# First attention of a two-layer gated block: context products cut into quarters, output rows and query blocks moved to other steps

## The diff under test

The context product is made in quarters of 128 columns: the first in step 2, the second in step 3, the last two after the steps. The output rows of the batch before are spread over the steps as 3, 3, 1 and 1 blocks where they were 2, 2, 2 and 2. VectorE turns the last query blocks at the end of their own batch, after `updated_stats`, and GpSimd divides the last queries before it makes the tail of the next `x`, not after.

```diff
@@ GpSimd
-                for u in range(3):
+                for u in range(4):
                     divide_queries(b, u)
                 if b + 1 < NB:
                     tail_of(b + 1, xh, xn[:], "x")
-                divide_queries(b, 3)
-                if b + 1 < NB:
                     tail_of(b + 1, ch, cx[:], "c")
@@ TensorE
-            def contexts(b, columns, done):
-
+            def contexts(b, j):
+
+                pe.wait_ge(S["kt_copied"], 4 * b + j + 1)
+                columns = slice(j * P, (j + 1) * P)
                 for t in range(NT):
                     mm = pe.matmul(acc_ps[:, 0, columns], ct[:, t, :], kt[:, t, columns], start=t == 0,
                                    stop=t == NT - 1)
-                if done:
+                if j == HT - 1:
                     mm.then_inc(S["g_mm"], 1)
+
+            out_tiles = ((0, 1, 2), (3, 4, 5), (6,), (7,))
...
                         if i == 0:
                             pe.wait_ge(S["g_copied"], b)
                             pe.wait_ge(S["m_biased"], b)
+                        for t in out_tiles[i]:
+                            if t == 4:
+                                wait(pe, S["o_copied"], 2 * (b - 1))
+                            out_rows(b - 1, t)
+                            if t == 1 and b >= 2:
+                                pe.wait_ge(S["ct_copied"], b + 1)
+                                turn_out(b - 2)
+                    if i >= 2:
                         if i == 2:
-                            wait(pe, S["o_copied"], 2 * (b - 1))
-                        out_rows(b - 1, 2 * i)
-                        if i == 0 and b >= 2:
-                            pe.wait_ge(S["ct_copied"], b + 1)
-                            turn_out(b - 2)
-                        out_rows(b - 1, 2 * i + 1)
+                            wait(pe, S["o_copied"], 2 * b - 1)
+                        contexts(b, i - 2)
                 pe.wait_ge(S["kt_copied"], 4 * b + 3)
                 turn_keys(b, 3)
-                wait(pe, S["o_copied"], 2 * b - 1)
-                contexts(b, slice(0, 3 * P), False)
-                pe.wait_ge(S["kt_copied"], 4 * b + 4)
-                contexts(b, slice(3 * P, 4 * P), True)
+                contexts(b, 2)
+                contexts(b, 3)
                 pe.wait_ge(S["g_copied"], b + 1)
@@ VectorE
                     if i >= 1:
                         turn_blocks(b, i - 1)
-                    elif b >= 1:
-                        turn_blocks(b - 1, 3)
                     sum_queries(b, i)
                 if b >= 2:
                     updated_stats(dve, env, b - 2, S, env["mv2"])
+                turn_blocks(b, 3)
                 if b == 1:
...
-            turn_blocks(NB - 1, 3)
             update(NB - 2)
```

## The computation

```python
qh = jnp.einsum('bcn,oc->bon', q, Wq).reshape(b, HEADS, DIM_HEAD, -1)   # q = layernorm(x)
kh = jnp.einsum('bcn,oc->bon', k, Wk).reshape(b, HEADS, DIM_HEAD, -1)   # k = v = context
vh = jnp.einsum('bcn,oc->bon', v, Wv).reshape(b, HEADS, DIM_HEAD, -1)
qh = jax.nn.softmax(qh, axis=-2) * SCALE
kh = jax.nn.softmax(kh, axis=-1)
context = jnp.einsum('bhdn,bhen->bhde', kh, vh)
out = jnp.einsum('bhde,bhdn->bhen', context, qh)
out = out.reshape(b, HIDDEN, -1)                                        # HIDDEN = 8 * 64
out = jnp.einsum('bcn,oc->bon', out, Wo) + bo[None, :, None]
norm = jnp.maximum(jnp.sqrt(jnp.sum(out * out, axis=1, keepdims=True)), 1e-12)
return out / norm * g * np.sqrt(DIM)
...
x = x + jnp.tanh(g_xattn[0]) * _L0_xattn_ref(_layernorm(x, axis=-1), ctx_4096, ctx_4096, ...)
```

## The kernel as it stood

| | |
|---|---|
| time, median of three | 1755.54 us |
| the profiled execution's own time | 1753.44 us |
| its span | 1751.7 us |
| TensorE (PE) busy, whole kernel | 1608.9 us, 92% |
| VectorE (DVE) busy | 1265.9 us, 72% |
| ScalarE (ACT) busy | 1025.0 us, 59% |
| GpSimd (POOL) busy | 791.8 us, 45% |
| granted TensorE clock, mean | 0.986 of full speed |
| one batch of the first attention, start to start | 36.88 us |

### One profiled run, no edit

How to read it: one execution, slowest core, us unless ns; L and a number is a source line. 1 busy time by engine, 2 the same in 40 slices (tenths; PEclk the granted TensorE clock), 3 DMA queues, 4 the chain that set the end, 5 groups by cost and what they waited for, 6 DMA issues and landing times. The chain is left out here.

```text
span 1751.7 us, 25796 instructions
## 1 busy us (share of the span) xinstructions
PE 1608.9 (92%) x9515; PEld 1389.8 (79%) x9515; DVE 1265.9 (72%) x1657; ACT 1025.0 (59%) x1620; POOL 791.8 (45%) x413
## 2 busy tenths in 40 slices
PE   4899989989998979999899999999999999689999
PEld 3777777777777767888689899899998999677887
DVE  3777888868888746777666887787887787566552
ACT  5676677676676532433477777777777777441000
POOL 2344334444333330000177888878877787610000
PEclk9999999999999989999899999999999999899999
DMA  8322232322323322333165666666756665703332
GB/s 284 80 78 61 64 82 71 87 60 61 82 64 91 122 66 83 97 96 96 38 128 136 146 141 144 141 135 149 149 137 133 134 145 146 220 24 96 96 96 72
DMA packets 146785, 189.64 MB, mean 108 GB/s; under 512 B 23408, under 2 KB 114672, under 8 KB 146672
## 3 DMA queue, kind: packets, MB, share of 16 engines
q1 hardware_dynamic: 146672, 188.17, 43.0%
HBM read 64.31 MB, written 8.45 MB: 42 GB/s over the span
## 5 line engine op out<-in xcount | busy, mean ns | idle before, releaser
L1297 POOL TENSOR_TENSOR x_pt_l<-x_pt_land,x_pt_h 128x1024 fp32r<-128x1024 f32 x128 | 304.9, 2404 | 125.3 <-ACT x_pt_h L1477 125.3
L1361 PE MATMUL acc<-x_pt_h,x_v_h 128*128 128x256 f32 x1024 | 290.6, 284 | 0.9 <-POOL x_v_l L1292 0.6
L1361 PE MATMUL acc<-x_pt_h,x_v_l 128*128 128x256 f32 x1024 | 291.1, 284 | 0.0
L1361 PE MATMUL acc<-x_pt_l,x_v_h 128*128 128x256 f32 x1024 | 290.2, 283 | 0.0
L320 POOL TENSOR_TENSOR a_qs<-a_qs,a_qrec 128x1024 f32<-128x1024 f32 x64 | 121.8, 1903 | 226.8 <-DVE a_qrec L597 226.8
L1361 PEld LDWEIGHTS acc<-x_pt_h,x_v_h 128*128 128x128 f32 x1024 | 193.6, 189 | 4.0 <-POOL x_v_l L1292 1.1
L1361 PEld LDWEIGHTS acc<-x_pt_l,x_v_h 128*128 128x128 f32 x1024 | 193.1, 189 | 2.6
L1361 PEld LDWEIGHTS acc<-x_pt_h,x_v_l 128*128 128x128 f32 x1024 | 193.5, 189 | 0.0
L1477 ACT ACTIVATE x_pt_h<-x_pt_land 128x1024 fp32r<-128x1024 f32 x128 | 128.3, 1050 | 84.0 <-PE acc L1361 57.0
L1556 DVE TENSOR_REDUCE x_smax<-work 128x1 f32<-128x1024 f32 x128 | 153.5, 1219 | 16.9 <-PE work L41 12.9
L1562 DVE STREAM_TRANSPOSE x_p<-x_p 128x1024 f32<-128x1024 f32 x128 | 156.5, 1237 | 10.0 <-ACT x_p L1470 2.9
(11 more groups left out here) (273 smaller groups left out, 4285.8 us busy)
## 6 DMA issues: line engine op xcount, KB each, us to landing
x_pt_land<-x_p SPq DMA_DIRECT2D x256, 256.0 KB, 4.9
a_qt<-a_qb SPq DMA_DIRECT2D x256, 128.0 KB, 2.7
f_lands<-f_blocks SPq DMA_DIRECT2D x112, 128.0 KB, 2.7
stage<-in_ctx SPq DMA_DIRECT2D x17, 512.0 KB, 4.0
X<-in_x SPq DMA_DIRECT2D x16, 512.0 KB, 11.2
w_rows<-in_L_ffn_W SPq DMA_DIRECT2D x16, 512.0 KB, 6.8
x_kn_f<-in_ctx SPq DMA_DIRECT2D x16, 512.0 KB, 6.3
x_rcp_all<-sums SPq DMA_DIRECT2D x64, 128.0 KB, 3.8
```

Of the source, the lines that this page charges most:

```text
L1297: pool.tensor_tensor(pt_l[h % 3][:, t], pt_land[h % 3][:, t], f32(pt_h[h % 2][:, t]), ALU.subtract).then_inc(S["pt_tail"], 1)
L1361: mm = pe.matmul(out, w[:, k, e, :], moving(x, k), start=k == 0 and e == 0 and n == 0, stop=k == NT - 1 and e == 1 and n == 2)
```

## On the chip

New time over old: 1.0067, so slower.

The changed kernel takes 1767.41 us (median of 8 runs, 1759.31 to 1775.77) against 1755.59 us (median of 8 runs of the kernel before). The ratio is 1.0067, with a 95% interval of 1.0044 to 1.0089: it is slower by 0.4% to 0.9%. The time lies outside the predicted range and on the other side.

The account below looks back on a forecast made before the run. TensorE, busy 92% of the first attention, bounds the gain at its idle 3.1 of 36.88 us a batch, about 50 us in 16. Taking 0.35 us over 15 batches, 5 us, plus half a microsecond at the end, gave 1750 us, range 1736 to 1757.

Parts of the forecast that it names:

- the last copy to `kt` is held by the context load: Before the last quarter: ScalarE's copy stands behind the next context's head, which waits 2.15 us for a load behind eight query moves.
- TensorE would wait about 1.4 us for this copy: Before the last quarter of the contexts: TensorE, out of the three-quarter product, waits some 1.4 us for ScalarE's last copy.
- a step of TensorE at 6.7 us: First attention: three output blocks at about 0.97 each, queries and keys 2.8, a turn 1.0, against VectorE's 5.98 us.
- steps 0 and 1 together at 13.2 to 13.4 us: First attention: TensorE's longer steps keep the first two steps of a batch as long as before.
- The step that failed: Before the last quarter: the wait of some 1.4 us was set against TensorE's gain, and 0.35 us a batch was taken.
- The gain of 0.35 us a batch: First attention: each batch 0.35 us shorter, over 15 batches 5 us.
- VectorE's turn of the second query blocks: After steps 0 and 1: it comes 0.2 to 0.5 us earlier, and with it moves, load, head and last copy.
- The strongest way to slower: First attention: longer TensorE steps delay maxima, moves and context load 0.4 us a batch, 6 in all, 1762 us; slower: chance 0.12.

## Looking back

### Why the prediction was wrong

**The main cause.** The kernel became slower, 1767.41 us for 1755.59 (by 0.67%, ratio 1.0044 to 1.0089), because the change joins TensorE's idle time into one gap in front of the last quarter of the contexts, where TensorE waits for ScalarE's last copy to `kt`, and the granted clock falls there. In 10 of 15 batches the clock went to half, 1.2 GHz, for 3.4 to 10.2 us; in one with a gap of 3.23 us it stayed there for 10 us, and the quarter and the products behind it that make the merged weights (the weight products) took 3.78 us each instead of 1.95 and 1.99. Over 80 to 600 us the mean clock was 0.93 after and 1.00 before. With the gap filled by twelve useless products a batch and nothing else altered, the clock was 1.00 and the kernel took 1743.29 us instead of 1767.41.

**That the last copy to `kt` is held by the context load: right.** The prediction read that ScalarE's last copy stands behind the head of the next context (ScalarE's first pass over it), the head behind its load, and the load behind eight moves of queries. With the copy put ahead of that head the wait fell to 0.16 us and the kernel took 1713.23 us.

**That TensorE would wait about 1.4 us for this copy: the direction right, the size too small, and its price missed.** The gap was 1.8 to 4.0 us, 2.6 us on average (39.4 / 15). Two sizes made the difference. The prediction put a step of TensorE at 6.7 us by adding the busy times of groups, and steps 0 and 1 together at 13.2 to 13.4 us as before; in the traces the next group starts before the last one's modelled end, the steps were 6.35 us apart (372.15, 378.50, 384.85), and both together took 12.7 us against 12.9 in a batch before, so TensorE came to the gap earlier. And the load varies: 3.8 us from issue to its head's start in a batch with a gap of 2.15 us, 5.6 us in the one with 3.96 (before it varied too, from 3.4 to 5.1 us).

**The step that failed** is the one that counted this wait as nothing but a lost gain. The sum has no term for the clock: it took durations at full clock for what stands behind the gap, without a reason. From 80 to 600 us the trace has 71.7 us at half clock, which is worth up to 36 us of work at full clock. The idle time as such did not grow: a batch before has 3.22 us of it (36.87 less 33.65 busy), in pieces of at most 1.32 us, and an undisturbed batch after has 2.84 us (35.81 less 32.97), of which 2.15 in one piece. These are the windows of two batches after, first one with half clock at its start and again at its end, then the undisturbed one:

```profile
367.18:408.06 40.88, 37.05 (x233) 33.45 (x233) 30.26 (x42) 26.00 (x50) 15.38 (x8) 0.88 0.25 65
483.75:519.56 35.81, 32.97 (x232) 30.05 (x232) 30.16 (x42) 25.89 (x50) 15.74 (x9) 1.00 0.28 76
```

The same products (x233 and x232 in the view) are 37.05 us of busy time in the one and 32.97 in the other.

**The gain of 0.35 us a batch: too small.** Where the clock held from start to end, two batches took 35.45 and 35.81 us, 1.1 us less than the 36.76 of before. About 0.6 us of this is VectorE's turn of the second query blocks, which the prediction had 0.2 to 0.5 us earlier: it began 20.8 us after the start of the weight products (where a batch is taken to begin) instead of 21.4, and the load was issued 6.5 us behind it, as in most batches before. Some 0.45 us is chance: these two batches had short loads, 3.45 and 3.81 us from issue to the head's start, against 4.1 on average before. So the change by itself gains some 0.7 us a batch, or 1.1 with the short loads. By these the sum is: 15 times 0.7 to 1.1 us gained, 10 to 17 us, and 1.6 us in the first batch; against them 28 to 35 us lost to the clock and to the longer gaps, together 16.6 us slower. The split is an estimate from two batches.

**The strongest way to slower, as it was written** (TensorE's longer steps delay the maxima and so the load), is not what happened, although it names a time near the measured one, 1762 for 1767.41 us. Where the clock held, the load was issued 27.2 us after the weight products, against 27.8 in most batches before, so earlier and not later; and with the contexts alone put back behind the steps, while the longer first steps stayed, the kernel took 1754.26 us.

The Trainium skill, in "TensorE: Matmul & The Clock Gate", section "What's actually happening", says that a monitor gates the clock by how busy the engine has been, between two states of 1.2 and 2.4 GHz, and that it looks in windows that run free of the kernel. This trace agrees with the two states (0.50 and 1.00). In this trace the fall does not follow from the length of the gap alone: the clock fell at a gap of 1.94 us and did not at one of 2.86.

### What to carry to other kernels

When work is moved out of a stage that ends in a wait, ask what the engine will do while it waits: here about the same idle time of TensorE cost more with most of it in one piece (2.15 of 2.84 us and more) than in several (at most 1.32 us each). A busy time that grows while the work does not, and a granted clock below 1.00 in the windows view, show it at once, and redundant products in the gap test it. Not every gap costs this: with the contexts back behind the steps TensorE waited 1.7 us once a batch and the clock held. Before moving work away from a wait, take what holds the wait out of its way: here a copy that needed nothing of the load stood behind it in ScalarE's order, and letting it pass turned 0.7% slower into 2.7% faster.

### What was not expected of the hardware

- The clock fell with gaps of some 2 us (1.94, 1.96 and 2.18 us and, in the kernel with the copy ahead, 2.10 and 2.12 us), and held behind others of 1.79, 1.88, 2.15, 2.85 and 2.86 us in the changed kernel's trace, and behind one of 1.98 us in the kernel with the contexts back behind the steps. What decides in the single case stays open.
- Whether such falls make a kernel's runs scatter more is not shown: 16.5 us lie between the fastest and the slowest of 8 runs after and 5.7 us in the 8 of before beside them, but 15.4 us in the 15 runs of the kernel before in the later rounds, and only 2.4 us in the 4 runs of the kernel with the copy ahead, which has two falls in its trace.
